# Gated cross-attention and FP4 feed-forward layer on eight cores: the attention's bias inputs loaded first, and a new order of the stages

## The chip, the cores and the metric

One Trainium2 chip, all 8 cores of it (cores 0 to 3 on one die, 4 to 7 on the other). Each core has half of one batch's rows (1024 rows of 512), that batch's 77 context rows, and all weights; the cores exchange nothing. The metric is the device time in microseconds of the slowest core.

## The reference, cut to what matters

```python
def xattn(memory, query, seq_mask, b):          # 8 heads of depth 64, 77 keys
    k_mem, v_mem = split(memory, 2, axis=2)
    logits = einsum('bhqd,bhkd->bhqk', Q * 64**-0.5, K) + b[0]
    logits = logits + -1e+30 * (1.0 - mask)
    return einsum('bhqk,bhkd->bhqd', softmax(logits), V)

def fp4_linear(x, w):                           # blocks of 16, scale = max|.|/6, grid 0 .5 1 1.5 2 3 4 6
    return einsum('bsk,nk->bsn', fp4_quant_dequant(x), fp4_quant_dequant(w))

x = x + tanh(g_xattn[0]) * xattn(ctx_2048, layernorm(x), mask, b)
n = layernorm(x)
h = silu(fp4_linear(n, w_gate)) * fp4_linear(n, w_up)          # 512 -> 1408
x = x + tanh(g_ffn[0]) * fp4_linear(h, w_down)                 # 1408 -> 512
```

## The kernel before, in words

Each core works on 8 tiles of 128 rows. The 1408 hidden columns are cut into 6 groups (five of 256, one of 128), so the weights come as 18 pieces: gate, up and down of each group, in the order of the list `PIECES`. Every piece is quantized on the core. Every matrix product of the feed-forward is three matmuls: both operands are split into a high and a low part, and hi*hi, hi*lo and lo*hi are summed.

All work is cut into **stages**, each on one engine, named by two letters and a number; t is a tile, u a half of a tile's heads (2t or 2t+1), i a weight piece:

- Loads, on SP's DMA queue: `XD` t (a tile of x), `V` (the context's values, six DMAs), `WA` i (a piece by rows, for its scales), `WD` i (the same piece by chunks), `WB` i (its scales to HBM), `WE` i (its scales back, spread over the partitions).
- The attention: `LN` t (statistics, DVE L843 to L847), `LP` t (POOL), `Q` t (ACT L732), `QT` t (transpose, PE L973), `QC` t (copy, ACT L745), `SC` u (logits, PE L995 and L998: first a matmul that puts the bias rows into PSUM, then the products), `SM` u (maximum and subtraction, DVE L878, L880), `EX` u (ACT L750), `RS` u (row sum, reciprocal, product, DVE L885 to L891), `PT` u (transpose, PE L973), `PC` u (copy, ACT L761; ahead of the first one stand the tanh of the two gates, L754, and the scaling of the values, L757), `PV` u (PE L1011), `Y` u (sum onto x, DVE L897).
- `B` (DVE L856 to L866): the bias row of mask and b, split into two parts; `SC` 0 waits for it.
- The quantized input of the feed-forward: `Z` t (statistics, DVE), `XP` (POOL), `XN` (ACT), `XS` (block scales, DVE L817 to L826), `XU` (POOL L653), `XR` (ACT), `XQ` (DVE L833), `XG` (POOL L653), `XT` t (transpose, PE L973), `XH` (ACT), `XL` t (low part, DVE L916).
- The weights: `WS` i (block scales, DVE L817 to L826), `WU` (POOL L686), `WR` (ACT), `WQ` (DVE L833), `WG` (POOL L691), `WC` (ACT), `WL` i (POOL L697).
- The feed-forward: `GU` n (gate and up of one tile and group, twelve matmuls, PE L1029 to L1031), `SI` (silu, ACT), `HM` n (product, DVE L935), then `HS`, `HU`, `HR`, `HQ`, `HG`, `HT`, `HH`, `HL` (quantization, transpose, split), `DN` n (down, PE L1053 to L1055), `DO` (sum onto x, DVE L963).

Each engine runs its stages strictly in the order that `make_order` (L291) gives. It is a list scheduler that runs when the kernel is built: `stages_of` (L171) holds each stage's engine, its supposed duration in ns and what it needs; the scheduler takes the engine that can start soonest, and of its stages that could start within `PATIENCE` of that the one with most work behind it, where `PACES` sets what a `GU` counts for and `URGENT` adds a bonus by the first letter of the stage's name. So numbers in these tables move instructions on all engines, SP's loads among them.

The loads at the start, before the ordered part: SP issues tile 0 of x, the context's keys and rows of piece 0 (L587, L590, L574). ACT issues four small loads on its own queue (L716, L718): the mask into 33 partitions, then b and the two gates g_xattn and g_ffn, each into all 128 partitions of one column. All four count on the one semaphore `consts_loaded`, and both `B` (L855) and `PC` 0 (L753) wait for all of them. There are two transpose banks in PSUM, taken in turns: a transpose waits until the stage that reads the one before the last is done.

Of the kernel before, what the change touches and what calls it, by code (L numbers as in the profile page):

```python
# [16 lines left out]
P = 128  # L17
# [6 lines left out]
REST = 32  # L24
# [36 lines left out]

PACES, LATENCY, PATIENCE = (1900, 2100, 4500, 200, 7500), 280, 100
URGENT = {'W': -10700, 'G': -4300, 'D': 14000, 'B': -4500, 'S': -2300, 'Z': -3000, 'X': 4500, 'H': 11200, 'A': -6000, 'E': 1500, 'Q': 3000}

# [102 lines left out]
def stages_of(tiles):  # L171
# [14 lines left out]
    def put(name, n, engine, ns, *before):  # L186
        needs = [(k, m) for k, m in before if m is not None and m >= 0]
        if n:
            needs.append((name, n - 1))
        stages[name, n] = (engine, ns, needs)  # L190

    def dve(n):
        return 130 + 1.04 * n

    def scales(n):
        return dve(n) + 450 + 6.85 * n / BLOCK
# [4 lines left out]
    def pool(n):  # L201
        return 70 + 1.95 * n

    def act(n):
        return 170 + 0.86 * n
# [3 lines left out]
    for t in range(tiles):  # L209
        put("XD", t, "SP" if t else "first loads", ISSUE if t else 700)  # L210
        put("LN", t, "DVE", 1000, ("XD", t), ("Q", t - 2))
        put("LP", t, "Pool", 950, ("LN", t))
        put("Q", t, "Act", 620, ("LP", t), ("QT", t - 1))
        put("QT", t, "PE", 600, ("Q", t), ("SC", 2 * t - 1))
        put("QC", t, "Act", 480, ("QT", t))
        for u in (2 * t, 2 * t + 1):
            put("SC", u, "PE", 1300, ("QC", t), ("Y", u - 2), ("B", 0))
            put("SM", u, "DVE", 980, ("SC", u))
            put("EX", u, "Act", 430, ("SM", u))
            put("RS", u, "DVE", 1080, ("EX", u), ("PT", u - 2))  # L220
            put("PT", u, "PE", 490, ("RS", u))
            put("PC", u, "Act", 500, ("PT", u))
            put("PV", u, "PE", 1200, ("PC", u), ("V", 0))
            put("Y", u, "DVE", 410, ("PV", u))
        put("Z", t, "DVE", 1000, ("Y", 2 * t + 1))
        put("XP", t, "Pool", 950, ("Z", t))
        put("XN", t, "Act", 620, ("XP", t), ("XT", t - 2))
        put("XS", t, "DVE", scales(512), ("XN", t), ("XU", t - 1))
        put("XU", t, "Pool", pool(512), ("XS", t))
        put("XR", t, "Act", act(512), ("XU", t), ("XG", t - 1))  # L230
        put("XQ", t, "DVE", code_steps(512), ("XR", t))
        put("XG", t, "Pool", pool(512), ("XQ", t))
        put("XT", t, "PE", 650, ("XG", t))
        put("XH", t, "Act", 600, ("XT", t))
        put("XL", t, "DVE", dve(512), ("XH", t))

    for i, (g, kind) in enumerate(PIECES):
        n = 4 * WIDTHS[g]
# [18 lines left out]
    for b, (p, g) in enumerate(CELLS):  # L257
        w = WIDTHS[g]
        for i in (0, 1):
            u = 2 * b + i  # L260
# [4 lines left out]
    for u, (b, tiles) in enumerate(UNITS):  # L265
        n = len(tiles) * WIDTHS[CELLS[b][1]]
# [24 lines left out]
def make_order(tiles):  # L291
# [22 lines left out]
    while ready:  # L314
# [11 lines left out]
        for start, s in options:  # L326
# [21 lines left out]
def flamingo_layer(nc, x, ctx_kv, mask, g_xattn, g_ffn, xattn_b, w_by_rows, w_by_chunks, out):  # L348
    S, D = x.shape
# [38 lines left out]
    with ExitStack() as stack:  # L388
# [3 lines left out]
        def sem(name):  # L392
            return stack.enter_context(nc.semaphore(name))
# [49 lines left out]
        minus_half, scalars, tanhs = columns[:, 36:37], columns[:, 37:40], columns[:, 40:42]  # L443
# [8 lines left out]
        att = bank("att", 2)  # L452
        down = bank("down")

        consts_loaded, k_loaded, v_loaded = sem("consts_loaded"), sem("k_loaded"), sem("v_loaded")
        zeroed, ident_made, bias_made, tanh_made = sem("zeroed"), sem("ident_made"), sem("bias_made"), sem("tanh_made")
        kT_made, v_scaled = sem("kT_made"), sem("v_scaled")
# [251 lines left out]
        def _(act):  # L709
            def make_codes(buf, code, made):  # L710
# [2 lines left out]
                act.activation(gapped_code(code, buf.shape[1]), cut, ACT.Copy, scale=CODE * PAST  # L713
                               ).then_inc(made, 1)

            act.dma_start(mask_i, mask[None, :].broadcast_to([REST + 1, KEYS])).then_inc(consts_loaded, 16)  # L716
            for n, src in ((2, xattn_b), (0, g_xattn), (1, g_ffn)):
                act.dma_start(scalars[:, n:n + 1], src[None, :].broadcast_to([P, 1])).then_inc(consts_loaded, 16)  # L718
            act.wait_ge(zeroed, 1)
            act.wait_ge(turn_filled, 1)  # L720
            for half in (0, 1):
                rows = slice(DH * half, DH * (half + 1))
                src = turn_bank(0)[rows, 0:PAIRS * KEYS].rearrange("p (a k) -> p a k", k=KEYS)
                act.activation(kT[rows, :, half, :], src, ACT.Copy, scale=DH ** -0.5).then_inc(kT_made, 1)

            for stage, n in ORDER:
# [23 lines left out]
                    act.activation(logits, logits, ACT.Exp).then_inc(exp_made, 1)  # L750
                elif stage == "PC":
                    if n == 0:
                        act.wait_ge(consts_loaded, 64)  # L753
                        act.activation(tanhs[:], scalars[:, 0:2], ACT.Tanh).then_inc(tanh_made, 1)  # L754
                        act.wait_ge(v_loaded, 16 * len(VALUE_PIECES))
                        act.wait_ge(tanh_made, 1)
                        act.activation(v[:], v[:], ACT.Copy, scale=tanhs[:, 0:1]).then_inc(v_scaled, 1)  # L757
# [55 lines left out]
        def _(dve):  # L813
# [38 lines left out]
            for stage, n in ORDER:  # L852
                if stage == "B":

                    dve.wait_ge(consts_loaded, 64)  # L855
                    dve.tensor_scalar(bias, mask_i, -1.0, 1.0, ALU.mult, ALU.add).then_inc(bias_made, 1)  # L856
                    dve.wait_ge(bias_made, 1)
                    dve.tensor_scalar(bias, bias, MASKED, scalars[0:REST + 1, 2:3], ALU.mult, ALU.add
# [34 lines left out]
                elif stage == "Y":  # L893
                    t, j = divmod(n, 2)
# [198 lines left out]
```

## Time and profile before

| | |
|---|---|
| time, median of 3 runs | 297.1 us (296.75 to 297.4) |
| profiled execution: its own time | 297.71 us |
| its span on the slowest core (core 4) | 295.9 us |
| spans of the eight cores | 289.5 to 295.9 us |
| busy: PE, DVE, POOL, ACT | 90%, 68%, 66%, 43% |
| the page's chain of waits, by engine | PE 73%, DVE 11%, DMA 9%, POOL 2% |

The span runs from a core's first to its last instruction; the program's time is 1.8 us more than the slowest core's span. The busy shares are means over the whole span; the slices show stretches that differ:

```profile
PE   1366789796998999999999999999999999999985
DVE  1486889889879979889681996667534445554643
POOL 6024498969749989969879799979897323231210
PEclk9999999996898799999999999999999999999999
```

One digit is one fortieth of the span, 7.4 us. PE is at 9 from slice 14 on, but for the end, and is broken up before. DVE is high up to slice 19 and POOL up to slice 27, with dips.

### The profile page before, as it was taken

What the parts mean: (1) busy time and instruction counts of PE and PEld (TensorE: products, weight loads), DVE (VectorE), ACT (ScalarE), POOL (GpSimd) and SP (SyncE); (2) the same over time, 40 slices, a digit from 0 to 9 for tenths busy, and PEclk for the clock granted to TensorE, in tenths of its full rate; (3) what the DMA queues carried; (4) which work ended last, traced back from release to release, by engine and by line L of the source; (5) the groups of instructions that cost most, each with busy time, mean ns of one, the idle gap of its engine ahead of it and who ended that gap; (6) DMA issues with size and microseconds to landing.
All of it is one profiled execution on the core that took longest, in us unless ns stands there. A gap on an engine that the chain in (4) does not pass through costs nothing.

```text
span 295.9 us, 4033 instructions; the slowest of 8 cores (289.5 to 295.9 us)
## 1 busy us (share of the span) xinstructions
PE 265.7 (90%) x1252; PEld 221.1 (75%) x1252; DVE 200.6 (68%) x521; ACT 126.7 (43%) x222; POOL 194.7 (66%) x188
## 2 busy tenths in 40 slices
PE   1366789796998999999999999999999999999985
PEld 0246577685885888888888888888888888888964
DVE  1486889889879979889681996667534445554643
ACT  2252446465564756965254354334434213221210
POOL 6024498969749989969879799979897323231210
PEclk9999999996898799999999999999999999999999
DMA  4546515502355553400538352643500000000112
GB/s 124 169 142 226 183 29 179 168 0 71 110 130 139 166 142 86 162 3 10 183 112 240 97 136 75 180 122 101 167 1 2 1 0 0 2 0 37 73 71 106
DMA packets 16497, 29.19 MB, mean 99 GB/s; under 512 B 7439, under 2 KB 7695, under 8 KB 16476
## 3 DMA queue, kind: packets, MB, share of 16 engines
q1 hardware_dynamic: 16000, 28.93, 32.9%
q8 instruction: 10, 0.16, 0.3%
q14 instruction: 11, 0.09, 0.1%
q10 hardware_dynamic: 476, 0.01, 0.1%
HBM read 25.76 MB, written 3.18 MB: 98 GB/s over the span
## 4 chain that ended last, share of the span: by engine, by line
PE 73%; DVE 11%; DMA 9%; POOL 2%; issue 2%; SPq 1%; ACT 1%; ACTq 0%; POOLq 0%
PE gu L1029 13%; PE gu L1031 13%; PE gu L1030 13%; PE down L1053 7%; PE down L1055 6%; PE down L1054 6%; PE tr L973 6%; PE att L998 4%; DMA columns<-g_ffn 3%; PE att L1011 3%; DMA x<-x 2%; DMA w_spread<-spread 2%; DVE w_scales L817 2%; PE att L995 2%; DVE codes L833 1%
## 5 line engine op out<-in xcount | busy, mean ns | idle before, releaser
L1029 PE MATMUL gu<-wgu_hi,xT_hi 128*128 128x512 f32 (+1 forms) x192 | 74.4, 388 | 0.0
L1031 PE MATMUL gu<-wgu_hi,xT_lo 128*128 128x512 f32 (+1 forms) x192 | 72.2, 376 | 0.0
L1030 PE MATMUL gu<-wgu_lo,xT_hi 128*128 128x512 f32 (+1 forms) x192 | 72.0, 375 | 0.0
L653 POOL TENSOR_TENSOR h<-h,scales 128x512 f32<-128x512 f32 (+2 forms) x27 | 24.4, 903 | 38.3 <-DVE scales L826 38.3
L691 POOL TENSOR_TENSOR w_in<-codes,w_spread 128x1024 f32<-128x1024 f16 (+1 forms) x18 | 40.1, 2230 | 5.9 <-DVE codes L833 5.8
L686 POOL TENSOR_TENSOR w_in<-w_in,w_spread 128x1024 f32<-128x1024 f32 (+1 forms) x18 | 34.4, 1912 | 14.3 <-DMA w_spread<-spread 14.2
L796 ACT ACTIVATE h<-gu 128x256 f32<-128x256 f32 (+1 forms) x48 | 17.3, 365 | 57.8 <-PE gu L1031 53.2
L1031 PEld LDWEIGHTS gu<-wgu_hi,xT_lo 128*128 128x128 f32 x192 | 36.5, 190 | 6.8
L1029 PEld LDWEIGHTS gu<-wgu_hi,xT_hi 128*128 128x128 f32 x192 | 36.8, 191 | 5.9
L1030 PEld LDWEIGHTS gu<-wgu_lo,xT_hi 128*128 128x128 f32 x192 | 36.7, 191 | 6.0
L935 DVE TENSOR_TENSOR h<-gu,h 128x256 f32<-128x256 f32 (+1 forms) x48 | 18.6, 392 | 30.5 <-ACT h L796 30.4
L1053 PE MATMUL down<-wd_hi,hT_hi 128*128 128x512 f32 x82 | 33.0, 403 | 1.4 <-DVE x L963 1.4
L1055 PE MATMUL down<-wd_hi,hT_lo 128*128 128x512 f32 x82 | 32.1, 392 | 0.0
L1054 PE MATMUL down<-wd_lo,hT_hi 128*128 128x512 f32 x82 | 32.0, 391 | 0.0
L653 POOL TENSOR_TENSOR h<-codes,scales 128x512 f32<-128x512 f16 (+2 forms) x27 | 24.0, 889 | 10.9 <-DVE codes L833 10.7
L833 DVE TENSOR_SCALAR codes<-codes 128x544 uint16<-128x544 uint16 (+3 forms) x53 | 24.6, 473 | 8.1 <-ACT codes L713 7.8
L1011 PEld LDWEIGHTS att<-v,spT 128*128 128x128 f32 x128 | 24.1, 278 | 4.8 <-ACT spT L761 4.4
L963 DVE SCALAR_TENSOR_TENSOR x<-down,columns,x 128x512 f32<-128x512 f32 x22 | 16.0, 729 | 16.4 <-PE down L1055 16.4
L1011 PE MATMUL att<-v,spT 128*128 128x64 f32 (+1 forms) x128 | 24.8, 364 | 2.3 <-ACT spT L761 2.3
L697 POOL TENSOR_TENSOR wgu_lo<-w_in,wgu_hi 128x1024 fp32r<-128x1024 f32 (+1 forms) x12 | 26.4, 2201 | 0.6 <-ACT wgu_hi L788 0.6
L817 DVE TENSOR_REDUCE w_scales<-w_rows 128x64 f32<-128x1024 f32 (+1 forms) x18 | 20.2, 1122 | 7.1 <-DMA w_rows<-w_by_rows 7.0
L713 ACT ACTIVATE codes<-h 128x512 f16<-128x512 bf16 (+2 forms) x27 | 14.8, 549 | 19.5 <-POOL h L653 19.5
(87 smaller groups left out, 471.1 us busy)
## 6 DMA issues: line engine op xcount, KB each, us to landing
w_rows<-w_by_rows SPq DMA_DIRECT2D x15, 512.0 KB, 4.4
w_in<-w_by_chunks SPq DMA_DIRECT2D x15, 512.0 KB, 4.7
w_spread<-spread SPq DMA_DIRECT2D x6, 512.0 KB, 5.4
w_spread<-spread SPq DMA_DIRECT2D x10, 256.0 KB, 4.1
x<-x SPq DMA_DIRECT2D x8, 256.0 KB, 6.1
out<-x SPq DMA_DIRECT2D x8, 256.0 KB, 2.0
spread<-w_scales SPq DMA_DIRECT2D x30, 32.0 KB
w_rows<-w_by_rows SPq DMA_DIRECT2D x3, 256.0 KB, 3.1
```

What stands on the lines that cost most here:

```text
L653: pool.tensor_tensor(blocks(buf), blocks(src[:, 0:n]), of_blocks(of[:, 0:n // BLOCK]), ALU.mult).then_inc(done, 1)
L686: pool.tensor_tensor(buf, buf, factors, ALU.mult).then_inc(w_units, 1)
L691: pool.tensor_tensor(by_chunk(buf, n), code[:, 0:piece_size(n)].rearrange("p (o c) -> p c o", c=factors.shape[1]), factors, ALU.mult).then ...
L697: pool.tensor_tensor(lo, by_chunk(w_piece(n)[0], n), hi.bitcast(F32), ALU.subtract).then_inc(w_split, 1)
L833: dve.tensor_scalar(run_of(bits, m, CODE_ROW), gapped_code(bits, m), ROUNDER, ROUNDER, ALU.add, ALU.subtract).then_inc(done, 1)
L1011: last = pe.matmul(att[:, n % 2, head * DH:(head + heads) * DH], spT[:, n % 2, s, :], v[:, n % 2, col:col + heads * DH], start=(s == 0), s ...
L1029: pe.matmul(dst, xT_hi[:, t, k, :], hi, start=(k == 0), stop=False)
L1030: pe.matmul(dst, xT_hi[:, t, k, :], lo, start=False, stop=False)
L1031: last = pe.matmul(dst, xT_lo[:, t, k, :], hi, start=False, stop=(k == KD - 1))
L1053: pe.matmul(sum_bank(number), hi, wd_hi[:, slot, k, :], start=first, stop=False)
L1054: pe.matmul(sum_bank(number), hi, wd_lo[:, slot, k, :], start=False, stop=False)
L1055: last = pe.matmul(sum_bank(number), lo, wd_hi[:, slot, k, :], start=False, stop=end)
```

## The change

Two things are changed.

**The small loads.** b is loaded first and into 33 partitions instead of 128 (all that `B` reads of it), then the mask. These two alone count on `consts_loaded`, and `B` waits for them alone. The two gates follow and count on a new semaphore, `gates_loaded`, for which `PC` 0 waits.

**The order.** In `stages_of` the durations of five stages of the attention on PE are smaller, `PACES` has other values, and `URGENT` has other bonuses, among them three for letters that had none (L, Y and P).

```diff
-PACES, LATENCY, PATIENCE = (1900, 2100, 4500, 200, 7500), 280, 100
...
+PACES, LATENCY, PATIENCE = (200, 2600, 4000, 18200, 10100), 280, 100
...
-        put("QT", t, "PE", 600, ("Q", t), ("SC", 2 * t - 1))
+        put("QT", t, "PE", 520, ("Q", t), ("SC", 2 * t - 1))
...
-            put("SC", u, "PE", 1300, ("QC", t), ("Y", u - 2), ("B", 0))
+            put("SC", u, "PE", 950, ("QC", t), ("Y", u - 2), ("B", 0))
...
-            put("PT", u, "PE", 490, ("RS", u))
+            put("PT", u, "PE", 400, ("RS", u))
...
-            put("PV", u, "PE", 1200, ("PC", u), ("V", 0))
+            put("PV", u, "PE", 880, ("PC", u), ("V", 0))
...
-        put("XT", t, "PE", 650, ("XG", t))
+        put("XT", t, "PE", 500, ("XG", t))
...
+        gates_loaded = sem("gates_loaded")
...
+            act.dma_start(scalars[0:REST + 1, 2:3], xattn_b[None, :].broadcast_to([REST + 1, 1])
+                          ).then_inc(consts_loaded, 16)
             act.dma_start(mask_i, mask[None, :].broadcast_to([REST + 1, KEYS])).then_inc(consts_loaded, 16)
-            for n, src in ((2, xattn_b), (0, g_xattn), (1, g_ffn)):
-                act.dma_start(scalars[:, n:n + 1], src[None, :].broadcast_to([P, 1])).then_inc(consts_loaded, 16)
+            for n, src in enumerate((g_xattn, g_ffn)):
+                act.dma_start(scalars[:, n:n + 1], src[None, :].broadcast_to([P, 1])).then_inc(gates_loaded, 16)
...
-                        act.wait_ge(consts_loaded, 64)
+                        act.wait_ge(gates_loaded, 32)
...
-                    dve.wait_ge(consts_loaded, 64)
+                    dve.wait_ge(consts_loaded, 32)
```

What the change moves, at three places. First ACT, from its first instruction. Before:

```order
L716 DMA h<-mask 33x77
L718 DMA columns<-xattn_b 128x1
L718 DMA columns<-g_xattn 128x1
L718 DMA columns<-g_ffn 128x1
L724 ACT_TABLE_LOAD [waits turn_filled]
```

Now:

```order
L717 DMA columns<-xattn_b 33x1
L719 DMA h<-mask 33x77
L721 DMA columns<-g_xattn 128x1
L721 DMA columns<-g_ffn 128x1
L727 ACT_TABLE_LOAD [waits turn_filled]
```

The loads that `B` needs are the first two now, and b has 33 rows. Still four issues.

Second PE, in the attention of tiles 2 and 3 (`xn` into `tr` is `XT` 0, `q` is a `QT`, `sp` a `PT`, L995 with L998 an `SC`, L1011 a `PV`). Before:

```order
L973 MATMUL tr0<-ident,q 128x128 x4
L973 MATMUL tr1<-ident,sp 128x128 x3
L973 MATMUL tr0<-ident,xn 128x128 x4
L1011 MATMUL att<-v,spT 128x128
L1011 MATMUL att<-v,spT 128x64
L1011 MATMUL att<-v,spT 128x128
L1011 MATMUL att<-v,spT 128x64
L973 MATMUL tr1<-ident,sp 128x128 x3
L995 MATMUL att<-wd_hi 128x308
L998 MATMUL att<-kT,qT 128x154 x2
```

Now:

```order
L976 MATMUL tr0<-ident,q 128x128 x4
L976 MATMUL tr1<-ident,xn 128x128 x4
L976 MATMUL tr0<-ident,sp 128x128 x3
L1014 MATMUL att<-v,spT 128x128
L1014 MATMUL att<-v,spT 128x64
L1014 MATMUL att<-v,spT 128x128
L1014 MATMUL att<-v,spT 128x64
L998 MATMUL att<-wd_hi 128x308
L1001 MATMUL att<-kT,qT 128x154 x2
L976 MATMUL tr1<-ident,sp 128x128 x3
```

Before, PE ran `QT` 3, `PT` 4, `XT` 0, `PV` 4, `PT` 5, `SC` 6. Now it is `QT` 3, `XT` 0, `PT` 4, `PV` 4, `SC` 6, `PT` 5. The stages are the same; `SC` 6 has gone ahead of `PT` 5, on which `PV` 5 and `Y` 5 hang.

Third DVE, ahead of the scales of weight piece 4. Before:

```order
L833 TENSOR_SCALAR codes<-codes 128x544
L916 TENSOR_TENSOR xT_lo<-tr1,xT_hi 128x512
L817 TENSOR_REDUCE scales<-xn 128x8x4
L821 TENSOR_SCALAR scales<-scales 128x36
L823 TENSOR_SCALAR scales<-scales 128x36
L826 RECIPROCAL scales<-scales 128x32
L885 TENSOR_REDUCE rowsum<-att 128x4
L887 RECIPROCAL columns<-rowsum 128x4
L891 TENSOR_TENSOR sp<-att,columns 128x308
L833 TENSOR_SCALAR codes<-codes 128x1056
L817 TENSOR_REDUCE w_scales<-w_rows 128x16x4
```

Now:

```order
L836 TENSOR_SCALAR codes<-codes 128x544
L836 TENSOR_SCALAR codes<-codes 128x1056
L820 TENSOR_REDUCE w_scales<-w_rows 128x16x4
L824 TENSOR_SCALAR w_scales<-w_scales 128x68
L826 TENSOR_SCALAR w_scales<-w_scales 128x68
L829 RECIPROCAL w_scales<-w_scales 128x64
L900 TENSOR_TENSOR x1<-att,x1 128x256
L888 TENSOR_REDUCE rowsum<-att 128x4
```

Before, `XL` 1, `XS` 3 and `RS` 9 stood between `XQ` 2 and `WQ` 3, `WS` 4. Now `WQ` 3 and `WS` 4 follow `XQ` 2 at once; `XL` 1 stands five stages further up, right behind `XS` 2, and `RS` 9 and `XS` 3 come after `WS` 4.

## Rows read from the trace of the kernel before

**Rows 1.** Spans and granted TensorE clock of the cores

```profile
core 0: 294.1 us, clock 0.959
...
core 4: 295.9 us, clock 0.975
core 5: 292.1 us, clock 0.930
...
core 7: 289.5 us, clock 0.971
```

**Rows 2.** Busy time by stretch, core 4: stretch, us; PE, PEld, DVE, ACT, POOL; clock; DMA

```profile
0.00:30.00 30.00, 14.03 (x49) 10.36 (x49) 15.33 (x41) 9.24 (x15) 10.56 (x31) 1.00 0.54 164
30.00:65.00 35.00, 30.09 (x114) 24.96 (x114) 30.15 (x81) 19.02 (x31) 28.37 (x32) 1.00 0.38 117
65.00:97.00 32.00, 27.29 (x135) 22.30 (x133) 28.02 (x73) 17.76 (x29) 22.96 (x22) 0.84 0.39 105
97.00:130.00 33.00, 33.00 (x172) 27.99 (x172) 28.31 (x75) 24.52 (x38) 29.99 (x23) 0.95 0.43 124
130.00:250.00 120.00, 120.00 (x569) 100.57 (x568) 76.71 (x184) 47.17 (x82) 93.27 (x65) 1.00 0.31 88
250.00:296.00 46.00, 41.25 (x221) 34.87 (x220) 22.10 (x71) 8.95 (x28) 9.59 (x17) 0.99 0.12 46
```

**Rows 3.** Timeline, core 4, 9 to 29 us: start, duration, engine, what, idle before

```profile
9.88 0.60 ACT L745 ACTIVATE qT<-tr 128x512 f32<-128x512 f32 x1 [1.27 <-PE tr L973]
11.39 0.20 DVE L856 TENSOR_SCALAR h<-h 33x77 f32<-33x77 int32 x1 [6.46 <-DMA columns<-g_ffn]
...
12.97 1.22 DVE L817 TENSOR_REDUCE w_scales<-w_rows 128x64 f32<-128x1024 f32 x1
...
13.09 0.59 PE L995 MATMUL att<-wd_hi 33*128 33x308 f32 x1 [3.24 <-DVE wd_hi L866]
...
17.49 0.43 SPq L587 DMA_DIRECT2D x<-x  x1
...
24.69 0.69 DVE L843 BATCH_NORM_STATS2 columns<-x 128x6 f32<-128x512 f32 x1 [3.55 <-DMA x<-x]
...
28.19 0.59 PE L995 MATMUL att<-wd_hi 33*128 33x308 f32 x1 [2.04 <-DVE x L897]
28.71 1.39 PE L998 MATMUL att<-kT,qT 128*128 128x154 f32 x4
```

**Rows 4.** DMA queues and issues, core 4, 0 to 5 us

```profile
q10 hardware_dynamic: 133, 0.01, 1.7%
...
w_rows<-w_by_rows SPq DMA_DIRECT2D x1, 512.0 KB, 6.9
```

**Rows 5.** DMA rate in 40 slices, core 4, 13 to 16.5 us

```profile
GB/s 70 164 70 164 140 70 117 140 94 0 0 0 0 0 0 0 0 0 0 0 0 0 0 0 0 0 0 0 0 0 0 0 0 0 0 0 0 0 82 199
```

**Rows 6.** The same `LN` 3 on core 0, then on core 5, then on core 7

```profile
25.89 0.69 DVE L843 BATCH_NORM_STATS2 columns<-x 128x6 f32<-128x512 f32 x1 [4.22 <-DMA x<-x]
...
20.95 0.70 DVE L843 BATCH_NORM_STATS2 columns<-x 128x6 f32<-128x512 f32 x1 [0.71 <-DMA x<-x]
...
22.34 0.69 DVE L843 BATCH_NORM_STATS2 columns<-x 128x6 f32<-128x512 f32 x1 [1.44 <-DMA x<-x]
```

**Rows 7.** Timeline, core 4, PE and POOL from 66 to 91 us

```profile
69.72 0.66 PE L973 MATMUL tr<-ident,sp 128*128 128x128 f32 x2 [2.23 <-DVE xT_lo L916]
...
76.71 0.79 PE L998 MATMUL att<-kT,qT 128*128 128x154 f32 x4
...
84.84 2.15 POOL L686 TENSOR_TENSOR w_in<-w_in,w_spread 128x1024 f32<-128x1024 f32 x1 [5.10 <-DMA w_spread<-spread]
```

**Rows 8.** What DVE waited for, core 4, 30 to 110 us: in total, times, longest

```profile
DVE x L897 <- PE att L1011: 2.1, 4, 0.6
```

**Rows 9.** Timeline, core 4: product `HM` 6 on DVE, first matmul of `GU` 9 on PE

```profile
115.33 0.41 DVE L935 TENSOR_TENSOR h<-gu,h 128x256 f32<-128x256 f32 x1
...
123.05 0.48 PE L1029 MATMUL gu<-wgu_hi,xT_hi 128*128 128x512 f32 x1
```

More of the change, by code:

```diff
@@ L60 @@
 SPLIT = {20, 21, 22}
-PACES, LATENCY, PATIENCE = (1900, 2100, 4500, 200, 7500), 280, 100
-URGENT = {'W': -10700, 'G': -4300, 'D': 14000, 'B': -4500, 'S': -2300, 'Z': -3000, 'X': 4500, 'H': 11200, 'A': -6000, 'E': 1500, 'Q': 3000}
+PACES, LATENCY, PATIENCE = (200, 2600, 4000, 18200, 10100), 280, 100
+URGENT = {'W': -80200, 'G': -29300, 'D': 77200, 'B': 39400, 'S': -27200, 'Z': 60500, 'X': 3100, 'H': 6100, 'A': -112600, 'E': 30800, 'Q': 30000, 'L': 22200, 'Y': 48400, 'P': 49800}
 CODE_ROW, CODE_GAP, TOP_ROW, TOP_GAP = 32, 2, 4, 1
```

## The prediction

> **What bounds the kernel now.** I read the stretches first, since the busy share of the whole span mixes two regimes. From 97 to 250 us PE is busy 153 of 153 us on the slowest core, and in the last 46 us it idles 4.75 [rows 2]. In that part no wait can be taken away; its length is PE's own work. Before 97 us PE is busy 14.0 + 30.1 + 27.3 = 71.4 us, so 25.6 us of PE's idle time lie there, 16.0 of them in the first 30 us. Whoever wants time must start PE's closed stretch earlier. From 30 to 97 us DVE is the fullest engine (30.2 of 35 and 28.0 of 32 us); its short waits lie between many small instructions. So the attention phase is a chain through DVE, with weights prepared beside it.
>
> Next the first 30 us in the timeline [rows 3]. The queries of tile 0 are ready when the copy at 9.88 ends, at 10.48. But the first logits start only at 13.09, as the bias is missing: DVE stood idle for 6.46 us, until 11.39, for the last of the four small loads, a gate, which the bias never reads. Then the scales of weight piece 0, which stand behind the bias in DVE's queue, start at 12.97, although their rows had landed at 1.66 + 6.9 = 8.6 [rows 4]. SP waits for these scales to store them, and behind that wait stand further loads, tile 3 of x among them: issued at 17.49, landed at 24.67, where DVE had been idle for 3.55 us [rows 3]. From there on DVE hardly stands still. That is the wait that ends last: not the logits' 2.6 us, but x tile 3.
>
> **Term 1, the small loads.** Nothing is removed but 95 tiny rows of b; the four issues stay, and the new semaphore costs an increment. The bias needs 33 + 33 rows; by 5 us this queue had already run 133 packets [rows 4], so I put its inputs at 5 us, which is also when the first statistics, ahead of the bias on DVE, had ended (11.39 - 6.46 = 4.9 [rows 3]). The bias takes 12.97 - 11.39 = 1.6 us, so it is done at 6.6 and hides behind the queries. Then the scales of piece 0 start at 8.6 instead of 12.97, which is 4.4 us earlier, and the first logits at about 10.6 instead of 13.09, 2.5 us earlier. The stores, the loads of piece 1 and tile 3 of x follow the scales: issue at 13.1, and with the same 7.2 us to land, x tile 3 is there at 20.3. DVE itself would be ready for it at 24.69 - 3.55 - 2.5 = 18.6. So the load still ends the wait, and the chain behind it starts 4.4 us earlier. Bounds: no gain if the queue was full in that time, 6.0 us if only DVE's readiness counted. The rate speaks for the middle: from 13.8 us until SP issued the rows of piece 1 the DMA engines moved nothing [rows 5], so the transfers move into a gap; some of it overlaps x tile 2 and the values, so I take 4.2.
>
> How much of an early start reaches the end? The eight cores answer that, since x tile 3 reaches them at different times [rows 1, 6]. Core 5 starts that `LN` 3.7 us before core 4 and ends 3.8 us before it. Core 7 starts it 3.6 us before core 0 and ends 4.6 before it. Core 0 starts it 1.2 us after core 4 and yet ends 1.8 us earlier, which is PE's clock (0.84 granted from 65 to 97 us on core 4 [rows 2]). So the start carries about one for one, give or take 2 us by the clock; I take 0.9 of 4.2: **-3.8 us**. Cores 5 and 7 gain less (they waited 0.71 and 1.44 us for that load [rows 6]), but they end earlier anyway, and the slowest core is the measure. ACT now runs `EX` 1 ahead of `Q` 1, which makes `QT` 1 and `PT` 0 behind it late by some tenths; the wait for x tile 3 covers that. The gates' loads have until about 18 us, and land by 11.
>
> **Term 2, the swaps on PE in the attention.** In four places something now stands ahead of a stage that DVE's `Y` waits for: `PT` 3 ahead of `PV` 2, `SC` 6 ahead of `PT` 5, `XT` 1 ahead of `PV` 6, `SC` 10 ahead of `PT` 9. What they take depends on PE's clock. From 28 to 65 us an `SC` lasts 1.9 us (0.59 and 1.39, overlapping [rows 3]), and its second part at 76.71 only 0.79 [rows 7]: these are PE's two levels, 1.2 and 2.4 GHz. The granted clock stands at 1.00 for both, so in the first stretch I trust the durations. At the low level the four cost at most 0.9 + 1.9 + 1.1 + 1.9 = 5.8 us (transposes at 0.3 us each: two took 0.66 at 69.72 [rows 7]). At the other end nothing: DVE waited only 2.1 us for `PV` before [rows 8], and other DVE work was put in between. Since DVE's own queue is the bound and holds the same work, I take **+1.0**, nearer to nothing.
>
> **Term 3, the supply of the feed-forward.** The scales of piece 4 have 2.3 us less DVE work ahead of them now (`XL` 1, `XS` 3 and `RS` 9 before, against what came up in exchange), and POOL stood idle 5.10 us for exactly that piece's spread scales [rows 7]. `XL` 1 is earlier too, and PE's transposes at 69.72 had waited 2.23 us for it. `GU` 0 no longer has `XT` 3 in front. PE idles 4.7 us from 65 to 97 [rows 2]; this bounds the gain, and below nothing it could lose what `XL` 3 costs (next part). I take **-1.2**, a quarter.
>
> **The rest.** From 97 us on only the order of PE's closed work changes. Some products come later in DVE's queue, `HM` 6 by 5.4 us of work, the most of those near PE's start. `GU` 9 waits for it and began 123.05 - 115.74 = 7.3 us after it was made [rows 9], so 1.9 us stay in hand. The last fourteen PE stages stand as before, so the end keeps its waits. 0.
>
> **Sum.** -3.8 + 1.0 - 1.2 = -4.0. The profiled execution would take 297.71 - 4.0 = 293.7; it lies 0.6 above the median of the runs, 297.1, so I forecast **293.1 us**.
>
> **The rivals.**
>
> *The low level holds and half of the swaps count.* For it: PE is broken up by waits all through the attention, and its `SC` took 1.9 us up to 65 us; DVE has no other work that could fill four waits. Against it: the work put in between. It costs 2.9 instead of 1.0, so 297.1 - 3.8 + 2.9 - 1.2 = 295.0. The Trainium skill ("TensorE: Matmul & The Clock Gate", section "What's actually happening") says that half clock is the default and that activity releases it. By that rule the plan's new `SC` and `PV` durations would not hold in a phase with gaps, and this rival would be the forecast. The durations up to 65 us agree; those at 76 us do not.
>
> *PE comes together earlier.* If pieces 3 and 4 are in time, nearly all of the 4.7 us of idle time before 97 goes: 3.8 + 3.7 - 1.0 = 6.5, so 290.6.
>
> *The loads hide it.* x tile 3 lands no earlier, as piece 0 by chunks, x tile 2 and the values are still on the way at 13 us. Then terms 2 and 3 alone remain: 296.9, no change. Against it: the empty slices [rows 5].
>
> *Slower: `SC` in front of DVE's next need.* All four swaps cost their full price at 1.2 GHz, 5.8 us, and term 3 gives nothing, since the same waits make the scales of piece 4 and `XL` 3 late (this one has 8.9 us more DVE work in front than before, and `GU` 3 stands behind it). -3.8 + 5.8 = +2.0, so 299.1. It decides from the point where the swaps cost more than the 3.8 us of the start. For it: PE's queue is strict, and DVE's too. Against it: that takes every `Y` to wait from end to end.
>
> **Numbers.** Forecast 0.58 (its own range 291.6 to 294.3), half of the swaps 0.16, PE earlier 0.12, hidden 0.05, slower 0.09. The range takes in the first three and reaches to 296.2; below 290.2 and above 296.2 I leave about 2 in 10. A difference of 0.2%, 0.6 us, is about what can be told from no change here. Faster: 0.58 + 0.16 + 0.12 = 0.86; same 0.05; slower 0.09.
>
> **What would show it.** Right: `B` starts at about 5 us, the first `WS` at about 8.6, the first `SC` at about 10.6, `LN` 3 at 20 to 21 on core 4's like; PE's closed stretch starts at 90 to 93 us and the end follows by as much. Term 2 is wrong if DVE's wait for L1011 (there L1014) in the attention is over 4 us or near 2. Term 3 is wrong if POOL still waits 5 us ahead of piece 4. The whole is wrong if `LN` 3 stays at 24 us, or if gaps open on PE between 97 and 250 us.

## The result, and the profile after

The changed kernel takes 297.94 us (median of 16 runs, 296.74 to 298.9), the kernel before 297.02 us (16 runs) in the same comparison: ratio 1.0032, 95% interval 1.0016 to 1.0048. It is slower by 0.3%, about 0.9 us. The forecast was 293.1 us, the range 290.2 to 296.2. Ratios below are all to the kernel before, from five rounds in which it ran on the same chip; an e-number names an experiment. Four of the experiments (e13 to e16) ran while one half of their chip was disturbed all the time, the runs of the kernel before too, so they have no ratio, and of them I use only stage times on cores 4 to 7.

The profiled execution of the changed kernel took 298.56 us. Its slowest core is core 3, but core 4 is much like it and can be held against [rows 1 to 9]. First the cores:

```profile
core 1: 291.1 us, clock 0.970
...
core 3: 296.7 us, clock 0.937
core 4: 295.2 us, clock 0.936
```

Now the page's busy tenths (core 3, the slowest):

```profile
PE   1569496898899998999999999999999999999985
...
DVE  2587789678787979988787867567655454445643
...
POOL 6116579696548959979899897995979552122310
PEclk9999997555579999999999999999999999999999
```

Against the rows of before PE has a hole in slice 5 (30 to 37 us), and its clock row a long dip (slices 7 to 12). The same stretches of core 4 as in [rows 2]:

```profile
0.00:30.00 30.00, 16.72 (x58) 12.46 (x58) 18.25 (x48) 11.06 (x19) 11.58 (x35) 1.00 0.70 205
30.00:65.00 35.00, 27.84 (x108) 22.81 (x108) 28.89 (x77) 17.28 (x29) 28.76 (x29) 0.73 0.28 82
65.00:97.00 32.00, 29.62 (x131) 24.55 (x132) 25.77 (x69) 17.91 (x30) 21.06 (x22) 0.71 0.39 103
97.00:130.00 33.00, 31.83 (x174) 26.79 (x173) 29.88 (x78) 22.31 (x37) 26.79 (x24) 1.00 0.37 110
```

The first 30 us hold 2.7 us more PE work than before and 2.9 us more DVE work: the earlier start is there. From 30 to 65 us PE and DVE both have less than before (27.8 against 30.1, 28.9 against 30.2), so what was gained is given back there. From 65 to 97 us PE idles 2.4 us instead of 4.7, but the granted clock is 0.71 instead of 0.84.

The start, timeline of core 4, beside [rows 3]:

```profile
5.31 0.19 DVE L859 TENSOR_SCALAR h<-h 33x77 f32<-33x77 int32 x1 [0.37 <-DMA h<-mask]
...
8.61 1.22 DVE L820 TENSOR_REDUCE w_scales<-w_rows 128x64 f32<-128x1024 f32 x1 [1.75 <-DMA w_rows<-w_by_rows]
...
10.44 0.62 PE L998 MATMUL att<-wd_hi 33*128 33x308 f32 x1 [0.69 <-ACT qT L748]
...
13.14 0.43 SPq L588 DMA_DIRECT2D x<-x  x1
...
19.98 0.69 DVE L846 BATCH_NORM_STATS2 columns<-x 128x6 f32<-128x512 f32 x1 [1.47 <-DMA x<-x]
...
23.48 0.59 PE L998 MATMUL att<-wd_hi 33*128 33x308 f32 x1
```

These are `B`, `WS` 0, `SC` 0, the load of x tile 3, `LN` 3 and `SC` 2. `SC` 2 starts 4.7 us earlier than before (28.19). Then PE and DVE, core 4:

```profile
29.56 0.70 DVE L846 BATCH_NORM_STATS2 columns<-x 128x6 f32<-128x512 f32 x1 [1.25 <-ACT q L735]
...
31.82 0.90 PE L976 MATMUL tr<-ident,sp 128*128 128x128 f32 x3 [3.70 <-DVE sp L894]
...
78.53 1.39 PE L1001 MATMUL att<-kT,qT 128*128 128x154 f32 x4
...
80.43 0.78 PE L1032 MATMUL gu<-wgu_hi,xT_hi 128*128 128x512 f32 x1
```

`PT` 2 waits 3.70 us. `GU` 0 starts at 80.43, 1.2 us later than before (79.23), although `SC` 2 was 4.7 us earlier; the same matmul of `GU` 0 took 0.48 us before. What DVE waited for on core 4 from 30 to 110 us, as in [rows 8], and the page's group for POOL's product with the spread scales (core 3):

```profile
DVE x L900 <- PE att L1014: 8.5, 7, 1.8
DVE columns L846 <- ACT q L735: 1.9, 2, 1.2
```

```profile
L687 POOL TENSOR_TENSOR w_in<-w_in,w_spread 128x1024 f32<-128x1024 f32 (+1 forms) x18 | 34.4, 1918 | 3.0 <-DMA w_spread<-spread 3.0
```

The 2.1 us of [rows 8] have become 8.5: the mark that the prediction had set for term 2 being wrong (over 4 us).

### The profile page after: what moved, and what is told of

It is laid out like the page before. It is cut to its first block, busy times and chain, and to the rows that moved or that the text cites. A ratio compares the mean times of both kernels' runs of the same rounds, so it can differ in the third digit from the quotient of the medians.

```text
span 296.7 us, 4031 instructions; the slowest of 8 cores (291.1 to 296.7 us)
## 1 busy us (share of the span) xinstructions
PE 266.5 (90%) x1252; PEld 221.8 (75%) x1252; DVE 201.6 (68%) x521; ACT 122.6 (41%) x220; POOL 194.8 (66%) x188
## 4 chain that ended last, share of the span: by engine, by line
PE 87%; DVE 4%; ACT 3%; issue 3%; DMA 2%; SPq 0%; ACTq 0%; DVEq 0%
PE gu L1032 14%; PE gu L1034 14%; PE gu L1033 14%; PE tr L976 9%; PE att L1014 7%; PE down L1056 6%; PE down L1058 6%; PE att L1001 6%; PE down L1057 6%; PE att L998 3%; DMA xn<-ctx_kv 2%; ACT q L735 1%; ACT spT L764 1%; DVE x L966 1%; ACT qT L748 1%
## 5 line engine op out<-in xcount | busy, mean ns | idle before, releaser
L799 ACT ACTIVATE h<-gu 128x256 f32<-128x256 f32 (+1 forms) x48 | 17.2, 366 | 55.1 <-PE tr L976 29.8
L1056 PE MATMUL down<-wd_hi,hT_hi 128*128 128x512 f32 x82 | 32.2, 393 | 1.4 <-DVE x L966 1.4
L654 POOL TENSOR_TENSOR h<-codes,scales 128x512 f32<-128x512 f16 (+2 forms) x27 | 24.1, 892 | 11.3 <-DVE codes L836 11.2
L1014 PEld LDWEIGHTS att<-v,spT 128*128 128x128 f32 x128 | 23.4, 275 | 6.4 <-ACT spT L764 6.3
L813 ACT ACTIVATE hT_hi<-tr 128x512 fp32r<-128x512 f32 (+2 forms) x27 | 13.9, 518 | 20.8 <-PE tr L976 20.6
```

What stands on the lines that cost most here:

```text
L654: pool.tensor_tensor(blocks(buf), blocks(src[:, 0:n]), of_blocks(of[:, 0:n // BLOCK]), ALU.mult).then_inc(done, 1)
L1014: last = pe.matmul(att[:, n % 2, head * DH:(head + heads) * DH], spT[:, n % 2, s, :], v[:, n % 2, col:col + heads * DH], start=(s == 0), s ...
L1056: pe.matmul(sum_bank(number), hi, wd_hi[:, slot, k, :], start=first, stop=False)
```

## The experiments

Loads, order and the level of PE's clock were varied apart. Besides times I compare stages by the start of their first matmul on PE in the profiled execution, as a mean over the eight cores. One caution goes with that: up to an `SC` the two orders have not done the same work. In the new order `PV` 3 stands ahead of `SC` 4 and `XT` 1 ahead of `SC` 8, in the order of before behind them; `XT` 3 stands ahead of `GU` 0 before and behind it now. The starts of `QT` 3, `QT` 4, `QT` 5 and `QT` 6 are marks ahead of which PE has run the same stages in both. The letters in the expectations stand for theories; each expectation says which part of the change would carry the time.

### Loads and order apart: e1, e2

e1 is the changed kernel with the tables of before, so only the small loads are new; e2 has the new tables and the loads of before.

```diff
 # e1, against the changed kernel (the five durations of stages_of as before, too)
-PACES, LATENCY, PATIENCE = (200, 2600, 4000, 18200, 10100), 280, 100
+PACES, LATENCY, PATIENCE = (1900, 2100, 4500, 200, 7500), 280, 100
...
 # e2, against the changed kernel
-                    dve.wait_ge(consts_loaded, 32)
+                    dve.wait_ge(consts_loaded, 64)
```

> The new small loads with the order of before. Theory A (the early start is worth 4 us by itself, and the new order gives it back in the attention): SC 0 at 10.5 to 12, LN 3 at 19 to 20.5, SC 2 at 24 to 25, PE's GU 3 at about 92 on every core, and 293 to 294 us, ratio about 0.988. Rival B (the early start is swallowed by the next waits or by PE's clock whatever the order is, and the order is neutral): 296.5 to 298, ratio 0.998 to 1.003.

> The new order with the small loads of before. Theory A: the order costs what the early start gives, so 300 to 302 us, ratio 1.010 to 1.017, with PE at the low level up to GU 0 as in the changed kernel. Rival B: about as before or as changed, 297 to 298.5, ratio 1.000 to 1.005.

e1: 294.09 us, ratio 0.9881 (0.9845 to 0.9916). e2: 301.68 us, 1.012 (1.0085 to 1.0154). The loads alone give 1.2%; the order alone costs 1.2%, and on top of the loads 1.0032/0.9881 = 1.5%, about 4.5 us.

### Which part of the order: e3, e4, e17

The two orders are spliced at a stage: the one up to it, then the other's sequence of what is left. All have the new loads.

```diff
-    ORDER = make_order(T)
+    FIRST = make_order(T, **OLD)
+    FIRST = FIRST[:FIRST.index(("QT", 6)) + 1]
+    ORDER = FIRST + [s for s in make_order(T, **NEW) if s not in set(FIRST)]
```

That is e3 (the order of before up to `QT` 6); e4 has `NEW` first and `OLD` behind, and e17 is e3 with `("QT", 3)`.

> The new small loads; all stages up to QT 6 (PE's last ahead of the first gate and up matmuls) in the order of before, the rest in the new order. Theory A (the loss is in the attention ahead of GU 0): 292.5 to 294 us, ratio 0.985 to 0.990, as the loads alone. Theory C (the loss is in the feed-forward's order, where GU 7 waits 0.86 us and more stands behind GU 3): 297 to 298.5, ratio 1.000 to 1.005.

> The new small loads; the stages up to QT 6 in the new order, the rest in the order of before. Theory A: as the changed kernel, 297.5 to 298.5 us, ratio 1.002 to 1.005, PE at 1.2 GHz up to GU 0 on most cores. Theory C: 293 to 294, ratio 0.987 to 0.990.

> The changed kernel with the order of before up to QT 3 and the new order of what is left behind it (the loads are the new ones). If the loss is made where the new order puts DVE's statistics and scales of later work ahead of RS 2 and SM 3 (the stretch from SC 2 to SC 4, 13.6 us in the changed kernel against 10.3 with the order of before), this kernel loses it no more: SC 2 to SC 4 takes 10.3 to 11 us, and the ratio to the kernel before is 0.991 to 0.996. If the loss lies in the new order of the later attention, the ratio stays at 1.000 to 1.005.

e3: 294.67 us, 0.9913 (0.9884 to 0.9942). e4: 299.42 us, 1.0057 (1.0038 to 1.0077). So the loss lies ahead of `QT` 6, in the attention; the new order behind it costs nothing that can be told from e1. e17: 1.0028 (0.9992 to 1.0064), not 0.991 to 0.996. Its `SC` 2 to `SC` 4 takes 10.1 us as hoped, 13.6 in the changed kernel; but `SC` 4 to `SC` 8 now takes 25.6 us instead of 23.6. At the common marks this is no loss that moved:

| | SC 2 to QT 3 | QT 3 to QT 4 | QT 4 to QT 5 | QT 5 to QT 6 |
|---|---|---|---|---|
| e1, order of before | 16.15 | 11.39 | 10.66 | 11.21 |
| e3, before up to QT 6 | 16.15 | 11.49 | 10.63 | 11.58 |
| changed | 17.05 | 14.74 | 10.28 | 12.51 |
| e17, before up to QT 3 | 15.97 | 14.42 | 9.70 | 12.80 |

Of the changed kernel's loss against e1 only 0.9 us is made up to `QT` 3, and e17 takes all of that away. The greater part, 3.3 us, is made between `QT` 3 and `QT` 4, and there e17 has the new order and loses nearly as much (3.0 us). A part of the 3.3 us is the clock: on core 2, at the low level through this stretch in both kernels, e1 takes 12.29 us and the changed kernel 14.75, 2.5 us more. Against e3, e17 differs in the stages between `QT` 3 and `QT` 6, and that costs what e3 had won.

### Single moves: e5, e6

```diff
 # e5
+    for stage, behind in ((("LN", 4), ("Y", 0)), (("LN", 5), ("XS", 0)), (("LP", 5), ("XU", 0))):
+        ORDER.remove(stage)
+        ORDER.insert(ORDER.index(behind) + 1, stage)
 # e6, the four swaps of term 2 undone
+    for stage, behind in ((("PT", 3), ("PV", 2)), (("SC", 6), ("PT", 5)), (("XT", 1), ("PV", 6)), (("SC", 10), ("PT", 9))):
```

> The changed kernel with three stages moved back about to where they stood before: LN 4 ahead of Y 1, LN 5 behind XS 0 on DVE, and LP 5 behind XU 0 on POOL. Theory D (waits that the order puts on DVE and PE make the loss, the first and largest being PE's 3.7 us ahead of PT 2, where LN 5 stands ahead of RS 2): PT 2 waits about 1.6 us instead of 3.7, and 295.5 to 296.5 us come out, ratio about 0.995. Rival E (the loss is PE's low level up to GU 0, and single waits are absorbed): 297.5 to 298.5, ratio 1.001 to 1.005.

> The changed kernel with four stages of PE moved back: PT 3 behind PV 2, SC 6 behind PT 5, XT 1 behind PV 6, SC 10 behind PT 9. Theory D: the waits of DVE for L1014 (5 to 6 us in the attention of the changed kernel against 2.1 before) fall by 3 us or so, and 295 to 296 us, ratio 0.992 to 0.995. Rival E: 297.5 to 298.5, ratio 1.001 to 1.005.

e5: 297.15 us, 1.001 (0.9983 to 1.0037): `SC` 2 to `SC` 4 is shorter by 0.8 us only, as `PT` 2 is still late. Up to `QT` 3 it takes 15.78 us, less than e1, and from `QT` 3 to `QT` 4 15.09. Four of its cores rise to the high level ahead of `QT` 3; the four that don't take 16.4 to 16.5 us, against 17.2 in the changed kernel. So with three stages moved most of the loss up to `QT` 3 is gone, and the greater one behind it stays. e6: 301.05 us, 1.0122 (1.0087 to 1.0157), worse than the changed kernel. It loses 1.4 us more up to `QT` 3 (18.44), where `PT` 3 is back behind `PV` 2; from `QT` 3 to `QT` 4, where `SC` 6 is back behind `PT` 5, it takes 14.54 us against 14.74. The four swaps on which term 2 rested, undone together, are not what the new order loses by. e6 leaves two moves of the same kind in place: `XT` 0 ahead of `PT` 4, on which `Y` 4 hangs, and `PV` 3 ahead of `SC` 4.

### Where the 3.3 us from SC 2 to SC 4 come from

Part of them is the mark: between `SC` 2 and `SC` 4 PE now runs `PV` 3 too. At the low level a `PV` is about 1.8 us (in the changed kernel two take 3.51 us, from 33.63 on), and at `QT` 3 0.9 us is left of the 3.3. But `PT` 2 is late, and for that ACT's queue gives a reason, of which the prediction had named just `EX` 1 and `Q` 1. In e1, which has the order of before, core 4:

```profile
26.58 0.41 ACT L753 ACTIVATE att<-att 128x308 f32<-128x308 f32 x1 [2.47 <-DVE att L883]
28.27 0.60 ACT L748 ACTIVATE qT<-tr 128x512 f32<-128x512 f32 x1 [1.28 <-PE tr L976]
28.77 0.80 ACT L735 ACTIVATE q<-x,columns 128x512 f32<-128x512 f32 x1
...
29.57 0.90 PE L976 MATMUL tr<-ident,sp 128*128 128x128 f32 x3 [1.34 <-DVE sp L894]
```

And in the changed kernel:

```profile
26.52 0.49 DVE L883 TENSOR_TENSOR att<-att,columns 128x308 f32<-128x308 f32 x1
...
28.16 0.60 ACT L748 ACTIVATE qT<-tr 128x512 f32<-128x512 f32 x1 [2.72 <-PE tr L976]
28.65 0.80 ACT L735 ACTIVATE q<-x,columns 128x512 f32<-128x512 f32 x1
29.36 0.42 ACT L753 ACTIVATE att<-att 128x308 f32<-128x308 f32 x1
```

L753 is `EX` 2, L748 `QC` 2, L735 `Q` 3. Before, ACT ran `EX` 2, `QC` 2, `Q` 3; now it runs `QC` 2, `Q` 3, `EX` 2. The input of `EX` 2 is ready at 27.01 (26.52 + 0.49), and ACT stands idle, but `QC` 2 waits for the transposes of `QT` 2 behind `SC` 3 on PE. So `EX` 2 starts 2.35 us after it could, `RS` 2 and `PT` 2 follow it, and DVE waits 1.25 us for `Q` 3 with `LN` 5, behind which `RS` 2 stands too. The order supposes 950 ns for an `SC` and 520 for a `QT`; here they take 1.9 and 1.06 us, so what the table puts first comes last. e5 moved `LN` 5 but left ACT's order, so its `RS` 2 waited for `EX` 2 instead, 1.50 us. e17 has ACT's old order here and loses nothing here. A kernel with `EX` 2 alone put back was not run, so what its delay is worth is not shown; as e5 keeps the delay and has little loss left at `QT` 3, it is less than it looks.

For the greater loss, from `QT` 3 to `QT` 4, PE on core 4, first in e1, then in the changed kernel:

```profile
39.71 1.06 PE L976 MATMUL tr<-ident,q 128*128 128x128 f32 x4
40.57 0.85 PE L976 MATMUL tr<-ident,sp 128*128 128x128 f32 x3
...
51.35 1.06 PE L976 MATMUL tr<-ident,q 128*128 128x128 f32 x4
```

```profile
40.68 1.06 PE L976 MATMUL tr<-ident,q 128*128 128x128 f32 x4
41.53 1.09 PE L976 MATMUL tr<-ident,xn 128*128 128x128 f32 x4
43.99 0.55 PE L976 MATMUL tr<-ident,sp 128*128 128x128 f32 x3 [1.36 <-DVE sp L894]
45.38 1.39 PE L1014 MATMUL att<-v,spT 128*128 128x128 f32 x8 [0.84 <-ACT spT L764]
...
55.16 1.06 PE L976 MATMUL tr<-ident,q 128*128 128x128 f32 x4
```

In e1 `PT` 4 follows `QT` 3 at once. In the changed kernel it starts 3.3 us after `QT` 3: `XT` 0 stands ahead of it, and then it waits for `RS` 4, and that for `EX` 4, whose input is ready at 40.54 and which starts at 42.27, behind `QC` 3 as `EX` 2 behind `QC` 2; in the order of before it stood ahead. In e17 `RS` 4 is done early (39.13), but `XT` 0 first waits 0.64 us for POOL and holds `PT` 4 back from 39.59 to 41.15. In both kernels `PV` 4 then waits 0.8 to 0.9 us for `PC` 4, which stands behind `XN` 1 and `XH` 0 on ACT now and stood ahead of them before. No run puts one of these moves back alone, so how the 3.3 us are shared is not shown.

### The level of PE's clock: e7 to e10

If the order suits PE's higher level, it should win once PE is held there. Idle-time matmuls of the identity go into PE's waits in the attention: they write into a PSUM bank that is free then, and nothing reads them. e7 puts 64 into the changed kernel, e8 60 into e1, e9 64 into e2, e10 60 into the kernel before.

```diff
+FILL = {("QT", 0): 8, ("SC", 0): 1, ("QT", 1): 5, ("PT", 1): 1, ("PV", 0): 1, ("PT", 2): 12, ("PT", 4): 6,
+        **{("PV", u): 2 for u in range(2, 10)}, **{("SC", u): 2 for u in (6, 7, 9, 11)},
+        **{("SC", u): 1 for u in (4, 5, 8, 10)}, ("PT", 8): 2}
...
+                for _ in range(FILL.get((stage, n), 0)):
+                    pe.matmul(gu[2][:, 0, 0:P], ident[:], ident[:], start=True, stop=True)
```

> The changed kernel, and on PE 70 or so idle-time matmuls (128x128, f32, into the bank of gate and up that nothing uses before GU 2) ahead of the stages that wait, up to PT 9, about as long as the waits. They compute nothing that is used. If they raise PE to 2.4 GHz in the attention: Theory E (the new order is good where PE is at the high level, and the loss is the clock): 291 to 293.5 us, ratio 0.98 to 0.987. Theory D (the order's waits are on DVE's side whatever the clock): 296 to 298, ratio 0.997 to 1.002. If PE stays at 1.2 GHz: 299 to 301.

> The loads alone with the order of before, and such idle-time matmuls ahead of its stages that wait. If PE rises to 2.4 GHz in the attention, Theory E: as much better than the loads alone as the level gives, 290.5 to 292.5 us, ratio 0.978 to 0.985. Theory D: DVE is the bound there, so 293.5 to 294.5, ratio 0.987 to 0.990.

> The new order with the small loads of before and the 64 idle-time matmuls of the filled changed kernel. If the parts add (loads worth 3 to 4 us at either level of PE, the order worth its sign only by the level): 292 to 293.5 us, ratio 0.983 to 0.988, so the same order that cost 1.2% alone is faster than before by more than 1%. If the order is good only together with the early start: 296 to 299.

> The kernel before and 60 idle-time matmuls, nothing of the change. If PE's level is worth 3 us with the order of before, as it was with the new loads: 293.5 to 295 us, ratio 0.988 to 0.993. The new order with them (e9) should then beat it by 1 to 2.5 us. If the wait for x tile 3 is all that bounds the start: 296.5 to 297.5.

| ratio to the kernel before | without | with idle-time matmuls |
|---|---|---|
| neither | 1 | e10 0.9917 (0.9888 to 0.9946) |
| loads | e1 0.9881 | e8 0.9786 (0.9754 to 0.9818) |
| order | e2 1.0120 | e9 0.9887 (0.9857 to 0.9917) |
| both | 1.0032 | e7 0.9725 (0.9688 to 0.9761) |

e7 takes 288.92 us, the fastest of all, with more work on PE than any kernel without them. The order costs 1.2 and 1.5% without them and gains 0.3 and 0.6% with them. Of these two gains the first can't be told from nothing and the second barely, as the intervals overlap or touch; that the loss is gone is beyond them. The idle-time matmuls are not the same in the two orders either, and e8 holds the level less well: of the 128 `SC` on eight cores, 14 have a second part of over 1.3 us in e8 and 2 in e7. The loads gain 0.9 to 1.6% in all four pairs. Core 4 of e7, ACT and PE at the place read above, then the filler matmuls on the page and its clock row:

```profile
26.35 0.60 ACT L753 ACTIVATE qT<-tr 128x512 f32<-128x512 f32 x1 [3.23 <-PE tr L981]
...
27.55 0.42 ACT L758 ACTIVATE att<-att 128x308 f32<-128x308 f32 x1
...
30.02 0.55 PE L981 MATMUL tr<-ident,sp 128*128 128x128 f32 x3 [1.03 <-DVE sp L899]
```

```profile
PEclk9997999999999979999999999999999999999999
...
L994 PE MATMUL gu<-ident 128*128 128x128 f32 x128 | 20.8, 301 | 2.3 <-ACT kT L732 2.3
```

At the high level `QC` 2 comes 1.8 us earlier than in the changed kernel, `EX` 2 too, and `PT` 2 as well. The stages, us, means over eight cores:

| | SC 2 starts | to SC 4 | to SC 8 | to GU 0 | to GU 3 | to the end |
|---|---|---|---|---|---|---|
| before | 27.08 | 10.30 | 22.47 | 18.17 | 15.99 | 198.57 |
| e1, loads | 24.10 | 10.31 | 22.14 | 17.99 | 15.84 | 199.38 |
| changed | 24.21 | 13.59 | 23.62 | 18.07 | 15.12 | 199.59 |
| e17 | 24.49 | 10.13 | 25.59 | 17.87 | 15.10 | 204.69 |
| e8, loads, filled | 24.05 | 9.58 | 20.75 | 17.49 | 16.15 | 198.67 |
| e7, changed, filled | 23.82 | 11.20 | 20.61 | 15.66 | 13.70 | 200.05 |

(The end of e17 is of a chip on which the kernel before took 301.0 us.) From e1 to the changed kernel the order loses 3.3 + 1.5 us up to `SC` 8 and wins 0.7 from `GU` 0 on. From e8 to e7 it loses 1.6 up to `SC` 4, nothing to `SC` 8, and wins 1.8 + 2.4 up to `GU` 3; 1.4 go again behind that. At the common marks e7 is 0.6 us ahead of e8 at `QT` 3 (13.45 against 14.03), loses 1.4 up to `QT` 4 (12.82 against 11.39) and is 0.4 behind at `QT` 6, where the changed kernel is 5.2 behind e1. So the high level takes most of the order's loss in the attention away, and its gain comes around `GU` 0.

### How much filling: e11, e12

e11 is e7 with the three stages of e5 moved back and fewer idle-time matmuls (`QT` 0: 5, `PT` 2: 8); e12 has only those up to `PT` 2, 28 of them.

> The filled changed kernel, with LN 4, LN 5 and LP 5 moved back as in the run on the statistics, and 5 instead of 8 idle-time matmuls ahead of QT 0, 8 instead of 12 ahead of PT 2: a try at a faster kernel. The wait ahead of PT 2 falls by 0.8 us and SC 0 starts 1 us earlier: 287.5 to 288.9 us, ratio 0.968 to 0.973. If fewer idle-time matmuls let PE fall to 1.2 GHz on some cores: 289 to 291.

> The changed kernel with idle-time matmuls only up to PT 2 (28 of the 64). If the level must be held through the attention: PE falls back to 1.2 GHz by about 45 us, and 294 to 297 us, ratio 0.99 to 1.0. If the first 30 us make the gain: 289 to 290.5, ratio 0.973 to 0.978.

e11: 291.7 us, 0.9828 (0.979 to 0.9867), a miss: cheaper by seven matmuls and worse than e7, with `SC` 4 to `SC` 8 at 21.7 us instead of 20.6; which of its two changes does it was not run apart. e12: 296.53 us, 0.9996 (0.9972 to 1.0019). Its first part is faster than e7's (`SC` 2 to `SC` 4 9.7 us against 11.2, `SC` 2 to `QT` 3 12.95 against 13.45), as no idle-time matmuls stand in it behind `PT` 2. Without fillers `SC` 4 to `SC` 8 takes 24.7 us, more than in the changed kernel: on every core the second part of an `SC` is 0.79 us up to `SC` 4 and 1.39 or 1.40 at `SC` 6 and `SC` 7. The level has to be held through the attention, not reached once.

### Old start with the rest of the new order: e13 to e16, e18

e13 adds to e5 `PT` 3 behind `PV` 2 and `PV` 3 behind `SC` 4; e14 is e17; e15 is e7 without the six idle-time matmuls ahead of `PV` 2, `PV` 3, `SC` 4 and `SC` 5; e16 is e14 with 51 idle-time matmuls, e8's up to `PT` 2 and, but for two fewer ahead of `PT` 4, e15's behind it; e18 repeats e16.

> The changed kernel with LN 4, LN 5, LP 5 moved back and, on PE, PT 3 behind PV 2 and PV 3 behind SC 4, so that PE runs PT 2, PV 2, PT 3, SC 4, PV 3, SC 5 as before. Theory F (the 3.3 us between SC 2 and SC 4 come from these two places together): SC 2 to SC 4 takes 10.3 to 11 us instead of 13.6, and 294.5 to 295.5 us, ratio 0.990 to 0.995. Rival G (the loss moves on to the next places): 297 to 298, ratio 1.000 to 1.003.

> The new loads, the order of before up to QT 3, the new order behind it. Theory F: 294 to 295.5 us, ratio 0.988 to 0.994, near the loads alone. Rival G: 296.5 to 298, ratio 0.998 to 1.003.

> The filled changed kernel without the idle-time matmuls ahead of PV 2, PV 3, SC 4 and SC 5 (58 of 64 are left). If these only delayed what stands behind them: SC 2 to SC 4 takes 9.7 to 10.5 us instead of 11.2 and 287.5 to 288.9 us, ratio 0.968 to 0.973. If PE falls to the low level for lack of them: 290 to 293.

> The order of before up to QT 3 and the new one behind it, with 52 idle-time matmuls. If the new order's gain lies behind QT 6 and its loss ahead of QT 3: 287 to 288.5 us, ratio 0.966 to 0.972, the fastest of all. If not: 288.5 to 291.

> The same mixed order with idle-time matmuls, which compute nothing that is used, in PE's waits of the attention. If both the start of the old order and the 2.4 GHz level are worth what they were by themselves (about 3.3 us less from SC 2 to SC 4 at the low level, 1.6 us at the high one), it is as fast as the filled changed kernel or faster: ratio 0.965 to 0.975. If the new order's start pays itself back later in the filled kernel, the ratio is 0.975 to 0.985.

e13 and e14 show `SC` 4 to `SC` 8 at 26.1 and 25.8 us on cores 4 to 7, as e17 does. e15 and e16 span 284.8 to 288.2 us on those cores, as e7 does (282.9 to 286.6 on all); more can't be read from their times. In e15 `SC` 2 to `SC` 4 takes 9.85 us on those cores, so most of what e7 takes more there than e8 goes with the six idle-time matmuls; `SC` 4 to `SC` 8 takes 22.7 instead. e18: 294.64 us against 301.04 of the kernel before on its chip, 0.9758 (0.9714 to 0.9802). That is just inside the second case expected, that the new order's start pays itself back, but the interval takes in part of the first and holds e7's ratio, so it does not decide. Neither shows a version better than e7.

## Why the prediction was wrong, step by step

**Term 1 was right**, in mechanism and in size. It put `B` at 5, `WS` 0 at 8.6, `SC` 0 at 10.6, the issue of x tile 3 at 13.1 and `LN` 3 at 20.3; they stand at 5.31, 8.61, 10.44, 13.14 and 19.98. By itself (e1) it is worth 1.2%, 3.5 us (2.5 to 4.6) of the 3.8 forecast.

**Term 2 is the step that failed**, in size and in mechanism. "Since DVE's own queue is the bound and holds the same work, I take +1.0": the runs show 4.8 us up to `SC` 8 (e1 to the changed kernel), or by the common marks 0.9 us up to `QT` 3 and 3.3 us from `QT` 3 to `QT` 4. The same work on DVE in another order did not keep DVE full: its waits for `PV` grew from 2.1 to 8.5 us. The four swaps on PE from which the term was built are not the cause (e6: undoing them costs 0.9% more). Nor was "in four places" complete: `XT` 0 ahead of `PT` 4 is a fifth, on which `Y` 4 hangs, and it stands in the stretch that loses most. On ACT `EX` 2 now stands behind `QC` 2, which waits for two matmul stages at 1.2 GHz, and starts 2.35 us after it could; `EX` 4 starts 1.73 us late behind `QC` 3, and `PC` 4 has gone behind `XH` 0. The error was to look for the cost in a list of PE's swaps, and at ACT only at the start: each engine's queue is strict, so an engine that is 43% busy hands a late stage of PE on to DVE. The runs show that the loss lies ahead of `QT` 6 (e3 against e4), mostly between `QT` 3 and `QT` 4 (e17 against e3), and that it is far smaller at the high level (e7 against e8); how the moves share it stays open.

**The clock.** That PE runs the attention at the low level was read rightly from [rows 3, 7], and the rival that half of the swaps count rested on it; its 2.9 us were too few, and undoing the moves that it counted gains nothing (e6). On core 4 the changed kernel stays at 1.2 GHz longer: [rows 7] have a second part of `SC` of 0.79 us at 76.71, here it still takes 1.39 us at 78.53, and `GU` 0 starts at 0.78 us a matmul where it had 0.48. The Trainium skill ("TensorE: Matmul & The Clock Gate", section "What's actually happening") says that half clock is the default and that activity releases it; the traces of e7 and e12 agree with that, in that the durations fall while PE's gaps are filled (0.79 us at `SC` 4 in e12) and rise again once they are not (1.40 at `SC` 6 on core 4).

**Term 3 was right in direction, from `GU` 0 on.** POOL's wait of 5.10 us ahead of piece 4 is gone (3.0 us in all on the page, and piece 4 starts at 80.11 instead of 84.84), and `GU` 0 to `GU` 3 is shorter by 0.9 us; I had 1.2 for the whole term. `SC` 8 to `GU` 0 gave nothing at the low level, though `XT` 1 and `XT` 3 no longer stand in it, and 1.8 us at the high one.

**The rest was put at 0** and costs up to 1.0 us behind `GU` 3 (199.59 against 198.57), a part of which is PE's new waits on core 4 from 97 us on, `GU` 7 for 0.9 us and `PV` 14 for 0.3. Of e1, which has no new order, the same stretch takes 0.8 more than before, so I don't put it all down to the order.

**The sum by measured terms**: -3.5 (e1) + 4.8 (`SC` 2 to `SC` 8) - 0.7 (`GU` 0 to `GU` 3) + 0.3 (the rest, from e1 to the changed kernel) = +0.9 us, which is the ratio measured. This is bookkeeping after the fact: its last three terms are stage times of one execution each. The rival that ended slower had the sign, 2 us above the kernel before, and its waits of DVE for `Y`, but by the four swaps, which e6 excludes, and with term 3 at nothing, which is not so. That the loads hide the early start is excluded by e1, and PE coming together earlier shows itself only in e7, whose `GU` 0 to `GU` 3 is 2.3 us shorter than before.

## What to carry to other kernels

When a table of supposed durations moves instructions, list the moves on every engine and ask of each what the moved instruction waits for at the durations that the trace shows, not those of the table; a lightly loaded engine can pass a delay on. Compare two orders at marks ahead of which both have done the same work; a mark that other stages have crossed puts the loss in the wrong place (here 3.3 us up to `SC` 4, but 0.9 up to `QT` 3). An order can cost time at one clock level and none at the other, as this one does: measure it together with what sets the level. An early start is worth its full price only if the order behind it lets it through, so run the parts of a combined change apart (here -1.2% and +1.5% in one change of +0.3%).

## What was not expected of the hardware

Matmuls that compute nothing made a kernel whose bound is PE faster: 0.8% on the kernel before, 3.1% on the changed one (0.9725/1.0032), though they take 20.8 us of PE's time in e7. On core 4 the granted clock from 65 to 97 us was 0.71 in the changed kernel, and 1.00 in e7, where an `SC`'s second part takes 0.79 us at `SC` 2 instead of 1.40:

```profile
24.02 0.79 PE L1008 MATMUL att<-kT,qT 128*128 128x154 f32 x4
...
30.00:65.00 35.00, 27.55 (x196) 23.75 (x196) 33.27 (x88) 20.48 (x34) 31.85 (x32) 1.00 0.34 100
65.00:97.00 32.00, 30.86 (x176) 26.18 (x176) 28.48 (x76) 21.45 (x36) 24.76 (x22) 1.00 0.44 130
```

The granted clock of a row is no proof of the level: it also stands at 1.00 from 0 to 30 us in the changed kernel, where the same stage takes 1.40 us at 24.00. And it is not enough to reach the high level early: with the fillers behind `PT` 2 taken away (e12), the stretch from `SC` 4 to `SC` 8 took 24.7 us against 20.6.
